# Eight-sequence attention sandwich on one core: the FFN's shifted input assembled in PSUM and normalised from there, its rounding placed behind the exps, and the first stage's loops written out

## The chip, the cores and the metric

One NeuronCore of a Trainium2 chip runs one program. The metric is device time in microseconds from the first to the last instruction as the runtime reports it, three runs, of which the median counts. The five engines are named as the profile names them: PE (TensorE matmuls), PEld (its weight loads), DVE (VectorE), ACT (ScalarE), POOL (GpSimd) and SP (SyncE, which here issues DMAs).

## What is computed

Eight sequences of 512 tokens with 128 channels go through a full-attention layer with a sandwich of layer norms (16 heads of 8 channels), and then through six layers of windowed attention (16 heads of 64 channels, window 32) and a gated FFN. The part that the change touches is the FFN's input: half of the channels are shifted by one token, then normalised.

```python
def shift_tokens(t):
    a, s = jnp.split(t, 2, -1)
    s = jnp.pad(s, ((0, 0), (1, 0), (0, 0)))[:, :-1]
    return jnp.concatenate([a, s], -1)

def ffn_layer(x, g, bln, W1, b1, W2, b2):
    mu = x.mean(-1, keepdims=True)
    var = ((x - mu) ** 2).mean(-1, keepdims=True)
    xn = (x - mu) / jnp.sqrt(var + 1e-05) * g + bln
    hg = xn @ W1 + b1
    a, gate = jnp.split(hg, 2, -1)
    return a * jax.nn.gelu(gate, approximate=False) @ W2 + b2

for i in range(DEPTH):
    x = attn_layer(shift_tokens(x), Wqkv[i], q_scale[i], k_scale[i], Wo[i]) + x
    x = ffn_layer(shift_tokens(x), ln_g[i], ln_b[i], W1[i], b1[i], W2[i], b2[i]) + x
```

## The kernel before, in words

The program has two parts, and in both every engine has its own instruction stream, written out by hand, with semaphores between them.

**First stage** (lines 60 to 570): the full attention. Each sequence is a `body(b)` of 64 steps (16 heads by 4 tiles of 128 queries). On each of the five streams the body of sequence 0 is written out, sequences 1 to 6 are the passes of a hardware loop (`Fori`, lines 225, 285, 376, 428 and 566), and sequence 7 is written out again. Of the lines that are named below, L531 on DVE takes the row maximum of a logit tile, L519 copies transposed probabilities out of PSUM, and L497 adds a sequence's residual, once for each body, in its step 13.

**Second stage** (from line 572): 48 iterations (6 layers by 8 sequences), all written out, and a shorter last pass. Iteration `it` runs the windowed attention of one sequence in 16 steps (4 tiles of 128 tokens by 4 groups of 4 heads), and the FFN of the sequence before it is laid between those steps. A step is, on PE: three matmuls into the projection bank Q0 or Q1 (L789 to L791), the scores (L811, L819), transposes of rotated q or k into bank TB (L805), transposes of the step before's probabilities into bank PB (L902), values into bank OB (L833). On DVE: squared norms `ss` (L1153), the score maximum (L1222), `nms` (L1229), the two rotary products `rot` and `t` (L1145, L1147), the copy of the transposes to `kT` or `qT` (L1164), the reciprocal `rs` (L1242) and the copy of the values `oTb` (L1255). On ACT: squares `sq` (L1021), in even steps three small instructions that end in `inv` (L1009, L1012, L1015), four exps (L1057), the copy `prT` (L1072) and in odd steps the value copy `vt` (L1003). On POOL: the multiplication of the probabilities by the reciprocals (L739) and the rotary sums (L723, L728). The next step's projection waits on PE for DVE's copy L1164 of the step before it.

The FFN's pieces sit at these steps `k` and share PSUM bank YB with the output projection `wo` (L895, in steps 2, 6, 10 and 14) and with the next sequence's own transposes:

- k = 2: DVE subtracts for the attention's low parts `xs_lo` (L1107, L1109), then PE runs `wo`.
- k = 3: PE shifts half of the channels into YB with two matmuls (L923, L925), and ACT copies the other half from X into `xs` (L1066).
- k = 4: DVE copies the shifted half into `xs` (L1180), and takes the statistics of `xs` (L68, L71); ACT computes `rstd` (L77, L79).
- k = 5: DVE normalises `xs` in place, four tiles of 128 by 128 (L1188), and PE transposes it into YB (L931).
- k = 6: ACT scales the transpose into `xnT` (L1039) and rounds it to `xn_hi` (L1042), both ahead of that step's four exps; DVE makes the remainder `xn_lo` (L1238) ahead of its reciprocal; then comes the residual `X` (L1247), for which PE's first hidden matmul (L843) waits, as it does for `xn_lo`.
- k = 7 to 9 and 12 to 14: the hidden products go on to `gel` (L1194 and L1201); k = 15 adds the result to X (L1207, once for each iteration).

The order on PE in the steps that hold `wo`, and the order on ACT in step 6, are said by these lines of before:

```python
last_mm = pe.matmul(YB[:, 0:DIM], oTb[:, p, :], wo[:, layer % 2, p * DIM:(p + 1) * DIM],
                    start=(p == 0), stop=(p == PAIRS - 1))
...
last_mm = pe.transpose(PB[0:KEYS, unit * P:(unit + 1) * P],
                       pr[:, (k + 1) % 2, unit, :], ident[:, :])
...
nc.scalar.activation(xnT[:, :], YB[:, :], ACT.Identity, bias=fw[:, FW_G + 1:FW_G + 2],
                     scale=fw[:, FW_G:FW_G + 1]).then_inc(S["xnT"], 16)
act.wait_ge(S["xnT"], base)
nc.scalar.copy(xn_p[0][:, :], xnT[:, :]).then_inc(S["xnh"], 16)
```

Of the kernel before, what the change touches and what calls it, by code (L numbers as in the profile page):

```python
# [15 lines left out]
P = 128  # L16
DIM = 128
BATCH, SEQ = 8, 512
TILES = SEQ // P
# [62 lines left out]
def build(nc, d, out):  # L82
# [3 lines left out]
    with ExitStack() as ctx:  # L86
# [76 lines left out]
        with ExitStack() as actx:  # L163
# [36 lines left out]
            with nc.Block() as block:  # L200

                @block.sync
                def _(sp):
# [21 lines left out]
                    with sp.Fori(1, BATCH) as b:  # L225
                        store(b)
# [3 lines left out]
                def _(pool):  # L230
# [54 lines left out]
                    with pool.Fori(1, BATCH - 1) as b:  # L285
                        body(b)
# [3 lines left out]
                def _(pe):  # L290
# [85 lines left out]
                    with pe.Fori(1, BATCH - 1) as b:  # L376
                        body(b)
# [4 lines left out]
                def _(act):  # L382
# [45 lines left out]
                    with act.Fori(1, BATCH - 1) as b:  # L428
                        body(b)
# [4 lines left out]
                def _(dve):  # L434
# [131 lines left out]
                    with dve.Fori(1, BATCH - 1) as b:  # L566
                        body(b)
# [24 lines left out]
            "xf sh xsd xn xnt xnT xnh xnl w1h w1l "  # L592
# [11 lines left out]
        with bctx:  # L604
# [169 lines left out]
            def _(pe):  # L774
# [73 lines left out]
                def body(it, first=False, last=False, tail=False):  # L848
                    base = STEPS * it
                    for k in range(STEPS):  # L850
# [26 lines left out]
                        if front and c % 2:  # L877
                            pe.wait_ge(S["rope"], n)
                            project_v(tt, c // 2, parity, xsT)
                        if k % 4 == 2 and not (first and t == 0) and not (tail and t > 0):  # L880
# [17 lines left out]
                        if not (first and k == 0) and not (tail and k > 0):  # L898
                            pe.wait_ge(S["pn"], base + k)
                            at_least(pe, S["pte"], base + k - 1)  # L900
                            for unit in range(4):
                                last_mm = pe.transpose(PB[0:KEYS, unit * P:(unit + 1) * P],  # L902
                                                       pr[:, (k + 1) % 2, unit, :], ident[:, :])
                            last_mm.then_inc(S["pt"], 1)
# [15 lines left out]
                        if k == 3:  # L920
                            pe.wait_ge(S["xr"], base)
                            row = TILES * ((it - 1) % BATCH)
                            pe.matmul(YB[:, 0:256], shift[:, 0, :], X[:, bass.ds(row, TILES), DIM // 2:DIM],  # L923
                                      start=True, stop=False)
                            pe.matmul(YB[:, 64:256], shift[:, 1, :], X[:, bass.ds(row, TILES - 1), DIM // 2:DIM],  # L925
                                      start=False, stop=True).then_inc(S["sh"], 16)
                        elif k == 5:
                            pe.wait_ge(S["xn"], base)
                            pe.wait_ge(S["xsd"], base)
# [57 lines left out]
            def _(act):  # L987
# [35 lines left out]
                def body(it, first=False, last=False, tail=False):  # L1023
                    base = STEPS * it
                    for k in range(STEPS):
# [10 lines left out]
                        elif k == 6 and not first:  # L1036
# [4 lines left out]
                            act.wait_ge(S["xnT"], base)  # L1041
                            nc.scalar.copy(xn_p[0][:, :], xnT[:, :]).then_inc(S["xnh"], 16)  # L1042
# [20 lines left out]
                        if k == 3 and not first:  # L1063
                            act.wait_ge(S["xr"], base)
                            xa = X[:, bass.ds(TILES * ((it - 1) % BATCH), TILES), :]
                            nc.scalar.copy(xs[:, :, 0:DIM // 2], xa[:, :, 0:DIM // 2]).then_inc(S["xf"], 16)  # L1066
# [36 lines left out]
            def _(dve):  # L1103
                def shifted_low(base):

                    dve.wait_ge(S["fxa"], base + 32)
                    dve.tensor_tensor(xs0[1][64:P, WINDOW + 1:WINDOW + SEQ], YB[64:P, 0:SEQ - 1],  # L1107
                                      xs0[0][64:P, WINDOW + 1:WINDOW + SEQ], ALU.subtract).then_inc(S["xlo"], 8)
                    dve.tensor_tensor(xs0[1][0:64, WINDOW:WINDOW + SEQ], YB[0:64, :],  # L1109
                                      xs0[0][0:64, WINDOW:WINDOW + SEQ], ALU.subtract).then_inc(S["xlo"], 8)  # L1110
# [55 lines left out]
                def between(it, k, base, first, ends):  # L1166

                    if k == 2 and not ends:
                        shifted_low(base)
# [8 lines left out]
                    if k == 4:  # L1178
                        dve.wait_ge(S["sh"], base)
                        dve.tensor_copy(xs[:, :, DIM // 2:DIM],  # L1180
                                        YB[:, 0:256].rearrange("p (t c) -> p t c", t=TILES)).then_inc(S["xsd"], 16)
                        dve.wait_ge(S["xsd"], base)
# [220 lines left out]
```

## Time and profile before

| what | value |
|---|---|
| median of three runs | 5194.15 us (5187.86 to 5210.87) |
| the profiled execution's own time | 5210.53 us |
| its span, first to last instruction | 5208.5 us |
| busy share: PE, PEld, DVE, ACT, POOL | 91%, 67%, 84%, 68%, 51% |
| granted TensorE clock, mean over the span | 0.977 |
| matmuls (MATMUL records) | 46208 |
| first stage, second stage | about 1190 us, about 4018 us |

The busy shares are averages over two stages with different limits. A busy PE is not a PE at its peak, since the ends of pipelined matmuls are modelled. The granted clock is 1.00 at 2.4 GHz and 0.50 at 1.2 GHz.

### The profile page before, as it was taken

The page shows a single profiled execution, that of the slowest core. Times are in us where ns is not written, and L with a number is a line of the kernel's source. Part 1 is how long each engine was busy: PE and PEld are TensorE (multiplying, and loading weights), DVE is VectorE, ACT ScalarE, POOL GpSimd, SP SyncE. Part 2 cuts the span into 40 slices and gives each one's busy share as a digit, 9 for nine tenths or more (in the row PEclk, how much of TensorE's full clock was granted, in tenths as well). Part 3 has the DMA queues.
Part 4 walks back from the last instruction along what each step waited for, and adds up shares of the span by engine and source line. Part 5 has one row for each costly group of instructions (what it writes and reads, how often), then busy time and mean ns, then how long its engine had stood idle before and what let it go on. Part 6 is the DMA issues. An engine that isn't in the chain of part 4 may idle for free. (4 is left out here: it accounts for less than half of the span.)

```text
span 5208.5 us, 133222 instructions
## 1 busy us (share of the span) xinstructions
PE 4746.6 (91%) x46208; PEld 3477.9 (67%) x46208; DVE 4354.3 (84%) x9905; ACT 3552.7 (68%) x11154; POOL 2674.4 (51%) x2522
## 2 busy tenths in 40 slices
PE   7999999997999899999999999999999999999996
PEld 4666666665667676676767667676766767666665
DVE  7888887887888888888888888888888888888886
ACT  3444444446777777777777777777777777777774
POOL 5555555555555555555555555555555555555452
PEclk9999999999999999999999999999999999999997
DMA  1000000002111111111111111111111111111111
GB/s 46 3 3 3 3 3 1 2 3 56 45 40 43 42 53 40 45 45 40 44 49 45 40 44 45 48 45 43 44 42 51 42 43 45 40 49 45 40 43 52
DMA packets 106093, 188.73 MB, mean 36 GB/s; under 512 B 20064, under 2 KB 26976, under 8 KB 105056
## 3 DMA queue, kind: packets, MB, share of 16 engines
q1 hardware_dynamic: 105440, 180.50, 13.1%
q8 instruction: 352, 5.77, 0.5%
q14 instruction: 301, 2.47, 0.2%
HBM read 25.23 MB, written 4.19 MB: 6 GB/s over the span
## 5 line engine op out<-in xcount | busy, mean ns | idle before, releaser
L1057 ACT ACTIVATE pr<-SB,nms,inv 128x96 f32<-128x96 f32 x3072 | 1281.1, 427 | 414.5 <-DVE nms L1229 411.6
L739 POOL TENSOR_TENSOR pr<-pr,rs 128x384 f32<-128x384 f32 x768 | 634.9, 827 | 1718.2 <-DVE rs L1242 1718.2
L723 POOL TENSOR_TENSOR rot<-rot,t 128x512 f32<-128x512 f32 x768 | 1009.4, 1314 | 5.8 <-DVE t L1147 5.8
L1021 ACT ACTIVATE sq<-Q 128x512 f32<-128x512 f32 x768 | 459.3, 598 | 407.8 <-PE Q L791 390.9
L789 PE MATMUL Q<-whi,xs_hi 128*128 128x512 f32 x1152 | 549.3, 477 | 204.9 <-DVE kT L1164 200.1
L1057 ACT ACTIVATION_READ_ACCUMULATOR pr<-SB,nms,inv 128x1 f32 x3072 | 610.7, 199 | 0.0
L1222 DVE TENSOR_REDUCE SB<-SB 128x4 f32<-128x384 f32 x768 | 429.3, 559 | 213.0 <-PE SB L819 211.4
L1145 DVE TENSOR_TENSOR rot<-Q,tab 128x512 f32<-128x512 f32 x768 | 530.9, 691 | 24.5 <-ACT sq L1021 22.7
L833 PE MATMUL OB<-prT,v 96*64 96x64 f32 x12288 | 528.6, 229 | 0.6 <-issue 0.6
L350 PE MATMUL OB<-probsT,vg 128*128 128x512 f32 x1024 | 526.8, 597 | 0.0
L1147 DVE TENSOR_TENSOR t<-Q,tab 128x512 f32<-128x512 f32 x768 | 522.2, 680 | 0.0
L1153 DVE TENSOR_REDUCE ss<-sq 128x8 f32<-128x512 f32 x768 | 518.6, 675 | 0.0
L833 PEld LDWEIGHTS OB<-prT,v 96*64 96x64 f32 x12288 | 422.4, 138 | 142.1 <-issue 142.1
L805 PE MATMUL TB<-ident,rot 128*128 128x128 f32 x3072 | 515.1, 291 | 2.1 <-POOL rot L728 2.1
L728 POOL TENSOR_TENSOR rot<-rot,inv 128x512 f32<-128x512 f32 x384 | 400.4, 1043 | 185.8 <-ACT inv L1015 184.4
L902 PE MATMUL PB<-ident,pr 128*96 128x128 f32 x3072 | 465.2, 274 | 2.6 <-POOL pr L739 2.6
L791 PE MATMUL Q<-wlo,xs_hi 128*128 128x512 f32 x1152 | 459.6, 399 | 0.0
L790 PE MATMUL Q<-whi,xs_lo 128*128 128x512 f32 x1152 | 458.8, 398 | 0.0
L1072 ACT COPY prT<-PB 96x512 f32<-96x512 f32 x720 | 421.6, 586 | 50.0 <-PE PB L902 43.8
L895 PE MATMUL YB<-wo,oTb 128*128 128x128 f32 x3072 | 409.8, 290 | 44.8 <-issue 44.3
L819 PE MATMUL SB<-kT,qT 64*64 64x96 f32 x12288 | 438.6, 259 | 0.0
L895 PEld LDWEIGHTS YB<-wo,oTb 128*128 128x128 f32 x3072 | 385.1, 204 | 67.5 <-issue 66.8
(147 smaller groups left out, 10056.2 us busy)
## 6 DMA issues: line engine op xcount, KB each, us to landing
v<-vt SPq DMA_DIRECT2D x384, 192.0 KB, 2.6
v<-vt SPq DMA_DIRECT2D x384, 128.0 KB, 2.4
v<-vt SPq DMA_DIRECT2D x288, 64.0 KB, 1.9
stage<-in_next SPq DMA_DIRECT2D x47, 224.0 KB, 3.0
v<-vz SPq DMA_DIRECT2D x96, 64.0 KB, 1.9
fw<-in_fw SPq DMA_DIRECT2D x6, 537.0 KB, 4.3
wo<-in_wo SPq DMA_DIRECT2D x6, 512.0 KB, 5.2
x_scratch<-x1s SPq DMA_DIRECT2D x8, 256.0 KB, 2.0
```

The source lines that it names most:

```text
L350: pe.matmul(OB[:, :], vg[:, h % 2, j, :], probsT[:, h % 2, j, :], start=(h == 0 and j == 0), stop=(h == -1 and j == TILES - 1)).then_inc(s ...
L723: pool.tensor_tensor(rot[:, c, :], rot[:, c, :], t2[:, c % 2, :], ALU.add).then_inc(S["rot0"], 1)
L739: pool.tensor_tensor(pr[:, k % 2, :, :], pr[:, k % 2, :, :], rs[:, k % 2, :].unsqueeze(2).to_broadcast([P, 4, KEYS]), ALU.mult).then_inc(S ...
L789: pe.matmul(dst, hi, whi[:, cols], start=True, stop=False)
L805: last = pe.transpose(TB[:, j * P:(j + 1) * P], rot[:, c, j * P:(j + 1) * P], ident[:, :])
L833: last = pe.matmul(OB[rows, j * P + qb * QB:j * P + (qb + 1) * QB], v[:, t % 2, qb, lo:lo + HD], prT[:, ring, unit * P + 64 * qb:unit * P ...
L895: last_mm = pe.matmul(YB[:, 0:DIM], oTb[:, p, :], wo[:, layer % 2, p * DIM:(p + 1) * DIM], start=(p == 0), stop=(p == PAIRS - 1))
L902: last_mm = pe.transpose(PB[0:KEYS, unit * P:(unit + 1) * P], pr[:, (k + 1) % 2, unit, :], ident[:, :])
L1057: nc.scalar.activation(pr[:, k % 2, unit, :], SH[:, h, j * KEYS:(j + 1) * KEYS], ACT.Exp, bias=nms[:, k % 2, unit:unit + 1], scale=inv[:, ...
L1145: dve.tensor_tensor(rot[:, c, :].rearrange("p (h e) -> p h e", e=HD), heads, cos.to_broadcast([P, 8, HD]), ALU.mult)
L1147: dve.tensor_tensor(t2[:, c % 2, :].rearrange("p (h w e) -> p h w e", w=2, e=HD // 2), halves, sin.to_broadcast([P, 8, HD]).rearrange("p h ...
L1153: dve.tensor_reduce(ss[:, c, :], sq[:, c % 2, :].rearrange("p (h e) -> p h e", e=HD), AX_X, ALU.add).then_inc(S["ss"], 1)
```

## The change

Five things are done.

1. The loops over sequences 1 to 6 of the first stage are written out on SP, POOL, PE, ACT and DVE.
2. In step 3 PE makes the whole shifted input in YB, with a third matmul (identity by the unshifted half, 256 columns), so that the copies L1066 on ACT and L1180 on DVE and their semaphores go. The statistics (step 4) and the normalisation (step 5) read YB, and the latter writes `xs`.
3. In step 6 ACT's rounding to `xn_hi` is behind the four exps, and DVE's `xn_lo` behind the reciprocal.
4. The transposes of the probabilities into PB stand ahead of `wo` on PE.
5. Of the two halves of `xs_lo` the first is made in step 1 and waits for the first half of its input alone; the second stays in step 2.

```diff
-                    with pe.Fori(1, BATCH - 1) as b:
+                    for b in range(1, BATCH - 1):
                         body(b)
...
+                        if not (first and k == 0) and not (tail and k > 0):
+                            pe.wait_ge(S["pn"], base + k)
+                            at_least(pe, S["pte"], base + k - 1)
+                            for unit in range(4):
+                                last_mm = pe.transpose(PB[0:KEYS, unit * P:(unit + 1) * P],
+                                                       pr[:, (k + 1) % 2, unit, :], ident[:, :])
+                            last_mm.then_inc(S["pt"], 1)
                         if k % 4 == 2 and not (first and t == 0) and not (tail and t > 0):
...
-                            pe.matmul(YB[:, 0:256], shift[:, 0, :], X[:, bass.ds(row, TILES), DIM // 2:DIM],
+                            y = YB[:, :].rearrange("p (t c) -> p t c", t=TILES)
+                            pe.matmul(y[:, :, 0:DIM // 2], ident[:, :], X[:, bass.ds(row, TILES), 0:DIM // 2],
+                                      start=True, stop=True)
+                            pe.matmul(y[:, :, DIM // 2:DIM], shift[:, 0, :], X[:, bass.ds(row, TILES), DIM // 2:DIM],
                                       start=True, stop=False)
-                            pe.matmul(YB[:, 64:256], shift[:, 1, :], X[:, bass.ds(row, TILES - 1), DIM // 2:DIM],
+                            pe.matmul(y[:, 1:TILES, DIM // 2:DIM], shift[:, 1, :],
+                                      X[:, bass.ds(row, TILES - 1), DIM // 2:DIM],
                                       start=False, stop=True).then_inc(S["sh"], 16)
                         elif k == 5:
                             pe.wait_ge(S["xn"], base)
-                            pe.wait_ge(S["xsd"], base)
...
-                            act.wait_ge(S["xnT"], base)
-                            nc.scalar.copy(xn_p[0][:, :], xnT[:, :]).then_inc(S["xnh"], 16)
...
-                        if k == 3 and not first:
-                            act.wait_ge(S["xr"], base)
-                            xa = X[:, bass.ds(TILES * ((it - 1) % BATCH), TILES), :]
-                            nc.scalar.copy(xs[:, :, 0:DIM // 2], xa[:, :, 0:DIM // 2]).then_inc(S["xf"], 16)
+                        if k == 6 and not first:
+                            act.wait_ge(S["xnT"], base)
+                            nc.scalar.copy(xn_p[0][:, :], xnT[:, :]).then_inc(S["xnh"], 16)
...
-                    if k == 2 and not ends:
-                        shifted_low(base)
+                    if k in (1, 2) and not ends:
+                        shifted_low(base, k - 1)
...
-                        dve.tensor_copy(xs[:, :, DIM // 2:DIM],
-                                        YB[:, 0:256].rearrange("p (t c) -> p t c", t=TILES)).then_inc(S["xsd"], 16)
-                        dve.wait_ge(S["xsd"], base)
-                        dve.wait_ge(S["xf"], base)
-                        layernorm_stats(dve, lambda j: xs[:, j, :], stats, mv, ln_f[0], ln_f[1], base - 16, 16)
+                        layernorm_stats(dve, lambda j: YB[:, j * DIM:(j + 1) * DIM], stats, mv, ln_f[0], ln_f[1],
+                                        base - 16, 16)
...
-                            dve.tensor_scalar(xs[:, j, :], xs[:, j, :], mv[:, j, 0:1], rstd[:, j:j + 1],
+                            dve.tensor_scalar(xs[:, j, :], YB[:, j * DIM:(j + 1) * DIM], mv[:, j, 0:1], rstd[:, j:j + 1],
                                               ALU.subtract, ALU.mult).then_inc(S["xn"], 4)
...
+                        if not tail:
+                            dve.wait_ge(S["exp"], 4 * (base + k + 1))
+                            dve.reciprocal(rs[:, k % 2, :], sums_b[:, k % 2, :]).then_inc(S["rec"], 1)
                         if k == 6 and not first:
                             dve.wait_ge(S["xnh"], base)
                             dve.tensor_tensor(xn_p[1][:, :], xnT[:, :], xn_p[0][:, :],
                                               ALU.subtract).then_inc(S["xnl"], 16)
-                        if not tail:
-                            dve.wait_ge(S["exp"], 4 * (base + k + 1))
-                            dve.reciprocal(rs[:, k % 2, :], sums_b[:, k % 2, :]).then_inc(S["rec"], 1)
```

What this does to the order is seen at three places, in the new file's own line numbers. The first is PE from the end of step 2 into step 4 of an iteration; the bank names are as above, `X` is the residual stream, `ident` the identity and `shift` the shift matrices. Before, from step 2's transposes to its values, and from step 3's values to step 4's projection:

```order
L805 MATMUL TB<-ident,rot 128x128 x4
L895 MATMUL YB<-wo,oTb 128x128 x8
L902 MATMUL PB<-ident,pr 96x128 x4
L833 MATMUL OB<-prT,v 64x64 x8
...
L923 MATMUL YB<-X,shift 128x256
L925 MATMUL YB<-X,shift 128x192
L789 MATMUL Q<-whi,xs_hi 128x512
```

Now the same two pieces:

```order
L805 MATMUL TB<-ident,rot 128x128 x4
L884 MATMUL PB<-ident,pr 96x128 x4
L902 MATMUL YB<-wo,oTb 128x128 x8
L833 MATMUL OB<-prT,v 64x64 x8
...
L924 MATMUL YB<-X,ident 128x4x64
L926 MATMUL YB<-X,shift 128x4x64
L928 MATMUL YB<-X,shift 128x3x64
L789 MATMUL Q<-whi,xs_hi 128x512
```

The four transposes into PB have changed places with the eight matmuls of `wo`, and one matmul more stands between step 3's values and step 4's projection.

The second place is DVE in step 6, from the copy of the transposes to the next step's norms. Before:

```order
L1164 COPY qT<-TB 128x512
L1238 TENSOR_TENSOR xn_lo<-xnT,xn_hi 128x512
L1242 RECIPROCAL rs<-sums_b 128x4
L1247 TENSOR_TENSOR X<-YB,X 128x128
L1255 COPY oTb<-OB 128x256
```

Now:

```order
L1166 COPY qT<-TB 128x512
L1237 RECIPROCAL rs<-sums_b 128x4
L1240 TENSOR_TENSOR xn_lo<-xnT,xn_hi 128x512
L1246 TENSOR_TENSOR X<-YB,X 128x128
L1254 COPY oTb<-OB 128x256
```

The remainder `xn_lo` stands between the reciprocal and the residual instead of ahead of both.

The third place is ACT in step 6, from the last of the small instructions to the copy of the probabilities. Before:

```order
L1015 ACTIVATE inv<-lg,log_scale 128x16
L1039 ACTIVATE xnT<-YB,fw 128x512
L1042 CAST xn_hi<-xnT 128x512
L1057 ACTIVATE pr,sums_b<-SB,nms,inv 128x96 x4
L1072 COPY prT<-PB 96x512
```

Now:

```order
L1018 ACTIVATE inv<-lg,log_scale 128x16
L1042 ACTIVATE xnT<-YB,fw 128x512
L1058 ACTIVATE pr,sums_b<-SB,nms,inv 128x96 x4
L1066 CAST xn_hi<-xnT 128x512
L1072 COPY prT<-PB 96x512
```

The cast has gone from one side of the four exps to the other.

## Rows read from the trace of the kernel before

**Rows 1.** The page's head: span and instruction count of the profiled execution.
```profile
span 5208.5 us, 133222 instructions
```
**Rows 2.** One line's instructions, L1207, up to 5160 us: min/median/max ns, first and last start.
```profile
L1207 DVE TENSOR_TENSOR X<-YB,X x47: 690/692/693, 1354.9 to 5148.9; 128x512 f32<-128x512 f32 x47
```
**Rows 3.** Busy time by stretch: length, engines, granted clock (PEclk), DMA share, GB/s.
```profile
2272.63:2297.50 24.87, 21.09 (x257) 15.80 (x256) 23.12 (x58) 18.42 (x64) 12.40 (x12) 1.00 0.13 33
2297.50:2311.20 13.70, 13.25 (x115) 10.43 (x116) 9.29 (x22) 8.28 (x27) 5.32 (x5) 0.75 0.12 31
2352.09:2433.67 81.58, 74.20 (x863) 56.29 (x864) 70.32 (x160) 62.67 (x205) 42.50 (x41) 1.00 0.17 43
```
**Rows 4.** Timeline of DVE at a loop's turn: start, us, instruction, idle before.
```profile
315.55 0.69 DVE L519 COPY probsT<-TB 128x512 f32<-128x512 f32 x1 [4.93 <-issue]
```
**Rows 5.** One line's instructions, L497: 195 to 930 us, then 920 to 1070 us.
```profile
L497 DVE TENSOR_TENSOR x1s<-ys,X x6: 679/682/684, 201.2 to 924.0; 128x512 f32<-128x512 f32 x6
...
L497 DVE TENSOR_TENSOR x1s<-ys,X x2: 682/682/682, 924.0 to 1064.8; 128x512 f32<-128x512 f32 x2
```
**Rows 6.** Timeline of DVE in step 1 of one iteration.
```profile
2358.43 0.69 DVE L1145 TENSOR_TENSOR rot<-Q,tab 128x512 f32<-128x512 f32 x1 [0.40 <-ACT sq L1021]
```
**Rows 7.** Timeline of PE in steps 2 to 4 of the same iteration.
```profile
2362.84 2.02 PE L895 MATMUL YB<-wo,oTb 128*128 128x128 f32 x16 [0.24 <-issue]
...
2369.75 0.70 PE L923 MATMUL YB<-X,shift 128*128 128x256 f32 x2
2370.29 0.49 PE L925 MATMUL YB<-X,shift 128*128 128x192 f32 x2
2370.48 0.53 PE L789 MATMUL Q<-whi,xs_hi 128*128 128x512 f32 x1
```
**Rows 8.** Timeline of ACT and of DVE in step 4.
```profile
2373.49 0.20 ACT L79 ACTIVATE rstd<-log_var 128x4 f32<-128x4 f32 x1
...
2373.49 0.16 DVE L1229 TENSOR_TENSOR nms<-SB,inv 128x4 f32<-128x4 f32 x1
```
**Rows 9.** Timeline of POOL and of DVE in step 5.
```profile
2376.52 1.28 POOL L723 TENSOR_TENSOR rot<-rot,t 128x512 f32<-128x512 f32 x1
...
2376.48 2.17 DVE L1188 TENSOR_SCALAR xs<-xs,mv,rstd 128x128 f32<-128x128 f32 x4
```
**Rows 10.** Lines of DVE that read PSUM, over the whole span: min/median/max ns.
```profile
L1194 DVE TENSOR_SCALAR gel<-YB,fw x144: 735/744/752, 1314.0 to 5182.5; 128x512 f32<-128x512 f32 x96, 85x512 f32<-85x512 f32 x48
...
L1247 DVE TENSOR_TENSOR X<-YB,X x192: 261/276/293, 1235.7 to 5161.5; 128x128 f32<-128x128 f32 x192
...
L1180 DVE COPY xs<-YB x48: 412/414/424, 1294.4 to 5163.3; 128x256 f32<-128x256 f32 x48
```
**Rows 11.** Timeline of PE, then of ACT, DVE and POOL, in step 6.
```profile
2381.21 0.50 PE L789 MATMUL Q<-whi,xs_hi 128*128 128x512 f32 x1 [1.85 <-DVE kT L1164]
...
2384.58 2.02 PE L895 MATMUL YB<-wo,oTb 128*128 128x128 f32 x16 [1.14 <-issue]
...
2387.58 0.50 PE L843 MATMUL YB<-xn_hi,w_hi 128*128 128x512 f32 x1
...
2384.57 0.62 ACT L1042 CAST xn_hi<-xnT 128x512 fp32r<-128x512 f32 x1
2385.09 0.42 ACT L1057 ACTIVATE pr<-SB,nms,inv 128x96 f32<-128x96 f32 x1
...
2386.88 0.18 DVE L1242 RECIPROCAL rs<-sums_b 128x4 f32<-128x4 f32 x1 [0.77 <-ACT pr L1057]
...
2387.14 0.83 POOL L739 TENSOR_TENSOR pr<-pr,rs 128x384 f32<-128x384 f32 x1 [2.15 <-DVE rs L1242]
```
**Rows 12.** Timeline of DVE and POOL at a subtraction L469; then L1238 over the span: min/median/max.
```profile
262.58 1.56 DVE L469 TENSOR_TENSOR kA_lo<-kf,kA_hi 128x512 f32 x1
...
262.06 1.54 POOL L248 TENSOR_TENSOR qg_lo<-qf,qg_hi 128x512 fp32r<-128x512 f32 x1
...
L1238 DVE TENSOR_TENSOR xn_lo<-xnT,xn_hi x48: 678/679/691, 1309.1 to 5172.8; 128x512 fp32r<-128x512 f32 x48
```

More of the change, by code:

```diff
@@ L224, in _ @@
                     store(0)
-                    with sp.Fori(1, BATCH) as b:
+                    for b in range(1, BATCH):
                         store(b)
@@ L284, in _ @@
                     body(0, first=True)
-                    with pool.Fori(1, BATCH - 1) as b:
+                    for b in range(1, BATCH - 1):
                         body(b)
@@ L375, in _ @@
                     pe.wait_ge(s_later, A_CONSTS)
-                    with pe.Fori(1, BATCH - 1) as b:
+                    for b in range(1, BATCH - 1):
                         body(b)
@@ L427, in _ @@
                     body(0, first=True)
-                    with act.Fori(1, BATCH - 1) as b:
+                    for b in range(1, BATCH - 1):
                         body(b)
@@ L565, in _ @@
                     body(0, first=True)
-                    with dve.Fori(1, BATCH - 1) as b:
+                    for b in range(1, BATCH - 1):
                         body(b)
@@ L590, in build @@
             "av oev wo xr "
-            "xf sh xsd xn xnt xnT xnh xnl w1h w1l "
+            "sh xn xnt xnT xnh xnl w1h w1l "
             "gate ge act aa u w2 xw "
@@ L897, in body @@
                             last_mm.then_inc(S["wo"], 4)
[L898 to L904, printed above, removed]
                         if not (first and k < 2) and not (tail and k > 1):
@@ L1103, in _, with shifted_low @@
             def _(dve):
[L1104 to L1110, printed above, removed]
+                def shifted_low(base, part):
+                    dve.wait_ge(S["fxa"], base + 24 + 8 * part)
+                    if part == 0:
+                        dve.tensor_tensor(xs0[1][64:P, WINDOW + 1:WINDOW + SEQ], YB[64:P, 0:SEQ - 1],
+                                          xs0[0][64:P, WINDOW + 1:WINDOW + SEQ], ALU.subtract).then_inc(S["xlo"], 8)
+                    else:
+                        dve.tensor_tensor(xs0[1][0:64, WINDOW:WINDOW + SEQ], YB[0:64, :],
+                                          xs0[0][0:64, WINDOW:WINDOW + SEQ], ALU.subtract).then_inc(S["xlo"], 8)
                 def split_high(it):
@@ L1283, in _ @@
                 dve.wait_ge(S["ones"], 7)
-                shifted_low(-16)
+                shifted_low(-16, 0)
+                shifted_low(-16, 1)
                 for c in range(4):
```

## The prediction

> **What bounds the kernel now.** I read the page's head first: a span of 5208.5 us [rows 1], 2.0 under the execution's own 5210.53. The sum below is made against 5210.5; that execution is 16 us above the median of 5194.15, and the three runs spread by 23. About 0.5% (26 us) is what a measurement of this kernel can tell from no change.
>
> Then the stages. In the first, one line that runs once a sequence gives the length of a body: the six starts from 201.2 to 924.0 are five bodies with a loop's turn behind each, 722.8 us, or 144.56 each; the next body, from 924.0 to 1064.8, has no turn and takes 140.8 [rows 5]. At a turn DVE stands for 4.93 us on nothing but issue [rows 4].
>
> In the second stage one line that runs once an iteration gives the pace: 46 steps from 1354.9 to 5148.9 [rows 2] are 82.48 us each. An iteration at full clock takes 81.58, with PE busy for 74.20 and DVE for 70.32 [rows 3]. So PE is nearest to its limit, and what counts is where it stands. The timelines of that iteration show the main stands: 1.85 us at the projection of step 6, which waits for DVE's copy `kT`, and 1.14 ahead of that step's `wo` [rows 11]. In another iteration the clock was 1.00 up to 2297.50 and 0.75 in the next 13.70 us, which are its steps 6 and 7 [rows 3]: half of that stretch ran at 1.2 GHz, behind the stand in front of step 6.
>
> **The change part by part.** *The loops.* Five turns go: 722.8 − 5 × 140.8 = **−18.8 us**. The two outer bodies are written out already, and the turn-free one is the price that I use. Nothing else lies on that path: all five streams have their loop over the same sequences.
>
> *Steps 1 to 3.* Half of `xs_lo`, 511 columns, goes into step 1: on DVE about the 0.69 of the rotary product there, ahead of which 0.40 stood idle behind ACT's squares [rows 6], so that product comes at most 0.29 later. Against it, the transposes into PB fill the 0.24 that PE stood ahead of `wo` [rows 7]. Ends +0.29 and −0.24; I take 0, as the two lie in one chain. The same swap in steps 10 and 14 I cost at nothing: `wo` is later by four short transposes, and its reader `X` on DVE stands ahead of `oTb` alone; without that cover it is 0.2 a step.
>
> *Steps 3 and 4.* A third matmul of 256 columns comes in front of step 4's projection. The nearest row is the first shift, 0.54 from its start to the next start; the other, at 192 columns, gives 0.19 [rows 7]. Against it the copies on ACT and on DVE go, the latter 0.414 [rows 10]. But step 4's exps wait for two things level with each other: ACT's small chain ends at 2373.69 and DVE's `nms` at 2373.65 [rows 8]. ACT's chain hangs on that projection. So DVE's 0.41 buys nothing while PE's 0.54 passes whole: **+0.54** an iteration (ends 0.19 and 0.54; the upper, as the new one has the same 256 columns).
>
> *Step 5.* The four normalisations took 2.17 us; they started 0.04 ahead of a POOL addition of 1.28, and what follows its end is 0.85 [rows 9]. So the first was held for POOL. DVE's lines that read PSUM aren't: 144 of `gel`'s first line lie between 735 and 752 ns [rows 10], though POOL is busy for 42.50 of 81.58 us [rows 3]. From PSUM I reckon 0.33 each: 744 ns at 512 columns, less 384 columns at 1.08 ns, the slope between 276 ns at 128 and 414 at 256 [rows 10]. Four are 1.32, **−0.85**. Ends: 0.276 each (−1.07) and 0.414 each (−0.51). PE's transposes and DVE's `kT` behind them move up alike, and the 1.85 at step 6 becomes 1.00.
>
> Two rules bear on this. The Trainium skill (Advanced Engine Details and Errata, VectorE Performance Modes) says that VectorE's two-port mode wants source and destination in SBUF and shares its second port with GpSimd, so that they block each other; by it the stall goes, as in the sum. The Trainium skill (VectorE: DVE Perf Modes, the section on the TRN2 errata) speaks against the step: it gives a fixed 58 cycles to an instruction from SBUF and 120 to one from PSUM. By that, as an estimate, four pay 62 cycles more at 0.96 GHz, 0.26 an iteration or 12 us in all, and the time would be 5170; the 276 ns from PSUM at 128 columns show no such surplus, and the rest of the sum doesn't rest on it.
>
> *Steps 6 and 7.* ACT's cast of 0.62 began at 2384.57 and goes behind the exps, which began at 2385.09 [rows 11]. They come up by 0.52 at least; I take 0.70, since they need not wait for the end of the scaling before them as the cast did, and ACT's exps began 0.10 ahead of the cast's end. DVE's reciprocal, which waited for them and ended at 2387.06, then ends near 2386.36; POOL's multiplication, which waited 2.15 for it and started 0.08 behind it [rows 11], lies from 2386.44 to 2387.27 with its 0.83. The exps end near 2386.1, the cast near 2386.65, and `xn_lo` wants to start there. It reads two SBUF inputs. A subtraction of the same shape that began inside a POOL instruction took 1.56 and ended 0.54 after that instruction did, while `xn_lo` in its old place, ahead of POOL's multiplication, never took over 0.691 [rows 12]. Now it falls into that multiplication. Held until POOL ends and then needing 0.54, it ends near 2387.8. Queued behind it on DVE are the residual `X`, for which PE's hidden matmul waits as it does for `xn_lo`, and `oTb`. `X` takes 0.276, so the hidden matmul starts near 2388.05 instead of 2387.58 [rows 11]: **+0.47**. Not held it would be +0.01; with exps only 0.52 earlier, +0.65. I take the middle one, as the overlap follows from the starts. The 0.5 that the transposes into PB fill of the 1.14 in front of `wo` is lost in it.
>
> *Sum of an iteration:* 0 + 0.54 − 0.85 + 0.47 = +0.16, times 47 = **+7.5 us**. Taken alone, the second stage's edits are about even.
>
> *The clock.* The mean iteration is 82.48 − 81.58 = 0.90 over the undisturbed one; 46 times that is 41.3 us lost, most of it to stretches at 1.2 GHz. They stand behind the longest stand of PE in the iteration. With 1.00 in place of 1.85 none that I found in step 6 is longer than the 1.14 that is borne today at full clock. I expect the falls to go: **−41.3**. Ends: nothing, and all.
>
> *Sum:* 5210.5 − 18.8 + 7.5 − 41.3 = 5157.9, **5158 us**; 0.7% under the median. I don't scale it to the median, since a run with fewer falls has less of them to lose and comes out at the same place.
>
> **The rivals.**
>
> *B, the falls stay.* The same stand is in every iteration, also in those that keep full clock [rows 3, 11], so it is not alone in causing them; the new order may make other stands, at step 4 or ahead of the hidden matmul. Then 5158 + 41.3 = 5199. Chance 0.13.
>
> *C, `xn_lo` isn't held*, because POOL's multiplication has moved up as far or begins late enough: 0.46 × 47 = 21.6 less, 5136. Chance 0.10.
>
> *D, the written-out loops bring nothing.* The change would not do what it says if the streams, now six bodies longer, stood at issue elsewhere. Bodies 0 and 7 are written out and the second takes 140.8 [rows 5], which speaks against it. 5158 + 18.8 = 5177. Chance 0.04.
>
> *F, small PSUM readers are dear:* the four normalisations at 0.414 without any gain from fewer columns, 0.34 more each iteration: 5158 + 16 = 5174. Chance 0.04.
>
> *E, slower.* The normalisation still writes `xs` in SBUF and takes its two scalars, mean and `rstd`, from there. If that is what has to wait for POOL, step 5 saves nothing, the stand of 1.85 and its falls stay, and the added matmul and the held `xn_lo` remain: +1.01 × 47 = 47.5, and 5210.5 − 18.8 + 47.5 = 5239. It decides from a saving in step 5 under 0.40, below which the time passes 5220. For it: no row has two scalars and a PSUM source. Against it: `gel`'s line writes SBUF with a scalar from there and is never held [rows 10]. Chance 0.07.
>
> **How the numbers follow.** My forecast A, with a spread of its own from 5122 to 5183 by the ends above, has 0.62, and 5158 is its time. The range runs from 5122, which holds C, to 5200, which takes in B, D and F; it leaves out E and some of the edges. Faster than 5168.2, 0.5% under the median, are C and about five sixths of A: 0.62. Within 0.5% are B, D, F and the rest of A: 0.30. Slower than 5220.1 is E, with a little of B: 0.08.
>
> **What would show it.** In the first stage, starts of the once-a-sequence line 140.8 apart throughout and no stand on issue on DVE. In step 5, four normalisations in about 1.3 us with none held, and a projection of step 6 that stands for about 1.0. In step 4, the projection 0.54 later behind three matmuls, and exps that wait for ACT's `inv` alone. In step 6, `xn_lo` at about 1.1 us instead of 0.68, ending 0.54 behind POOL's multiplication, and the hidden matmul behind it. In the second stage, iterations of about 81.7 us and a granted clock of 1.00. Wrong it would be if the first normalisation still takes over 1 us, if the clock still falls in the same steps, or if an iteration at full clock is longer than 82.2 or shorter than 81.1.

## The result, and the profile after

Four runs of the change have a median of 5145.28 us (5143.47 to 5146.43) against 5202.51 (5187.86 to 5216.38) before: a ratio of 0.9886, 95% interval 0.986 to 0.9912. The forecast was 5158, within 5122 to 5200. The profiled span is 5143.3 against 5208.5 [rows 1], 65.2 less. The same lines as before split that, for the change: L1206, once an iteration of the second stage; L497, once a sequence of the first, up to 930 us; and one iteration by engine, clock behind the five of them.

```profile
L1206 DVE TENSOR_TENSOR X<-YB,X x47: 690/692/693, 1338.7 to 5085.2; 128x512 f32<-128x512 f32 x47
```
```profile
L497 DVE TENSOR_TENSOR x1s<-ys,X x6: 679/680/682, 201.1 to 910.5; 128x512 f32<-128x512 f32 x6
```
```profile
2316.73:2398.11 81.38, 74.38 (x866) 56.90 (x865) 70.01 (x159) 61.82 (x203) 42.95 (x41) 1.00 0.17 43
```

The first L1206 comes 16.2 us earlier than L1207 did [rows 2], which is the first stage's share. From there to the last one the change takes 3746.4 us where the kernel before took 3794.0, 47.6 less: the mean iteration is 81.44 instead of 82.48. An iteration at full clock takes 81.38 instead of 81.58 [rows 3]. The other 0.84 of a mean iteration is clock: in the clock records the second stage fell to 1.2 GHz 26 times before, in as many of its 46 iterations, and once now. The remaining 1.4 us lie behind the last iteration.

Where the 0.20 of an undisturbed iteration comes from is read off one line that runs in every step, DVE's reciprocal, counted from the residual that begins the iteration. First the kernel before, then the change; the reciprocals are those of steps 3 to 7, that of step 6 before being in [rows 11].

```profile
2347.99 0.69 DVE L1207 TENSOR_TENSOR X<-YB,X 128x512 f32<-128x512 f32 x1 [2.18 <-PE YB L959]
...
2370.14 0.18 DVE L1242 RECIPROCAL rs<-sums_b 128x4 f32<-128x4 f32 x1
2375.48 0.18 DVE L1242 RECIPROCAL rs<-sums_b 128x4 f32<-128x4 f32 x1
2381.15 0.18 DVE L1242 RECIPROCAL rs<-sums_b 128x4 f32<-128x4 f32 x1
...
2392.57 0.18 DVE L1242 RECIPROCAL rs<-sums_b 128x4 f32<-128x4 f32 x1
```
```profile
2316.73 0.69 DVE L1206 TENSOR_TENSOR X<-YB,X 128x512 f32<-128x512 f32 x1 [2.17 <-PE YB L962]
...
2338.81 0.18 DVE L1237 RECIPROCAL rs<-sums_b 128x4 f32<-128x4 f32 x1
2344.37 0.18 DVE L1237 RECIPROCAL rs<-sums_b 128x4 f32<-128x4 f32 x1 [0.47 <-ACT pr L1058]
2349.22 0.18 DVE L1237 RECIPROCAL rs<-sums_b 128x4 f32<-128x4 f32 x1
2354.23 0.18 DVE L1237 RECIPROCAL rs<-sums_b 128x4 f32<-128x4 f32 x1 [0.64 <-ACT pr L1058]
2361.11 0.18 DVE L1237 RECIPROCAL rs<-sums_b 128x4 f32<-128x4 f32 x1
```

Against before they stand at −0.07 in step 3, +0.15 in step 4, −0.67 in step 5, −1.39 in step 6 and −0.20 in step 7, and −0.20 is kept to the end. So step by step: steps 1 to 3 gave 0.07, step 4 lost 0.22, step 5 gave 0.82, and between steps 5 and 7 0.47 was lost again.

Step 5 of that iteration, DVE and POOL:

```profile
2345.37 1.36 DVE L1187 TENSOR_SCALAR xs<-YB,mv,rstd 128x128 f32<-128x128 f32 x4
```
```profile
2345.41 1.28 POOL L723 TENSOR_TENSOR rot<-rot,t 128x512 f32<-128x512 f32 x1
```

POOL's addition lies over the four normalisations as before [rows 9], but they take 1.36 instead of 2.17. In step 6 it is the other way round:

```profile
2354.81 1.05 DVE L1240 TENSOR_TENSOR xn_lo<-xnT,xn_hi 128x512 fp32r<-128x512 f32 x1 [0.40 <-ACT xn_hi L1066]
2355.78 0.28 DVE L1246 TENSOR_TENSOR X<-YB,X 128x128 f32<-128x128 f32 x1
```
```profile
2354.49 0.83 POOL L739 TENSOR_TENSOR pr<-pr,rs 128x384 f32<-128x384 f32 x1 [1.43 <-DVE rs L1237]
```
```profile
2349.28 0.50 PE L789 MATMUL Q<-whi,xs_hi 128*128 128x512 f32 x1 [1.13 <-DVE kT L1166]
...
2352.65 2.02 PE L902 MATMUL YB<-wo,oTb 128*128 128x128 f32 x16 [0.70 <-issue]
...
2356.12 0.50 PE L843 MATMUL YB<-xn_hi,w_hi 128*128 128x512 f32 x1 [0.83 <-DVE X L1246]
```

`xn_lo` took 1.05 (before 0.68) and ended at 2355.86, 0.54 behind POOL's multiplication; the residual behind it let the hidden matmul go only then. PE's stands of 1.85 and 1.14 [rows 11] have become 1.13 and 0.70, with a new one of 0.83.

### The profile page after: what moved, and what is told of

Same layout as the page of the kernel before. It is cut to its first block and busy times, and to the rows that moved or that the text cites. A ratio compares the mean times of both kernels' runs of the same rounds, so it can differ in the third digit from the quotient of the medians.

```text
span 5143.3 us, 131687 instructions
## 1 busy us (share of the span) xinstructions
PE 4691.1 (91%) x46304; PEld 3458.3 (67%) x46304; DVE 4340.6 (84%) x9857; ACT 3513.8 (68%) x11106; POOL 2698.4 (52%) x2522
## 5 line engine op out<-in xcount | busy, mean ns | idle before, releaser
L723 POOL TENSOR_TENSOR rot<-rot,t 128x512 f32<-128x512 f32 x768 | 1031.3, 1343 | 5.2 <-DVE t L1149 5.2
L902 PE MATMUL YB<-wo,oTb 128*128 128x128 f32 x3072 | 380.1, 277 | 33.9 <-issue 33.4
L407 ACT ACTIVATE probsA<-SB,nmx 128x512 f32<-128x512 f32 x256 | 176.1, 688 | 327.4 <-DVE nmx L531 327.3
```

What stands on the lines that cost most here:

```text
L723: pool.tensor_tensor(rot[:, c, :], rot[:, c, :], t2[:, c % 2, :], ALU.add).then_inc(S["rot0"], 1)
```

## The experiments

Twelve kernels were run, each timed against the kernel before on the same chip; 5145 below is the change. The pace is that of the mean iteration, first to 47th residual of the run's trace by 46; falls are falls of the clock in that stretch, with their length in all, from the clock records.

| run | us | ratio to before, interval | pace, us | falls |
|---|---|---|---|---|
| before (first comparison) | 5202.5 |  | 82.48 | 26, 147 us |
| the change | 5145.3 | 0.986 to 0.9912 | 81.44 | 1, 3 us |
| loops_only | 5193.2 | 0.9973 to 0.9993 | 82.41 | 25, 137 us |
| no_psum_source | 5176.7 | 0.9936 to 0.9969 | 82.05 | 28, 99 us |
| no_third_matmul | 5126.6 | 0.984 to 0.9872 | 81.01 | 1, 3 us |
| old_step6 | 5108.3 | 0.9807 to 0.984 | 80.68 | 0 |
| sbuf_source | 5187.5 | 0.994 to 0.9973 | 82.38 | 32, 113 us |
| stand_filled | 5169.9 | 0.991 to 0.9943 | 81.59 | 0 |
| old_step6_wo_first | 5124.9 | 0.9821 to 0.9854 | 80.96 | 0 |
| old_step6_early_projection | 5016.5 | 0.9613 to 0.9645 | 78.77 | 0 |
| copy_back | 5146.1 | 0.9871 to 0.9904 | 81.44 | 1, 3 us |
| low_part_whole | 5127.4 | 0.9838 to 0.9871 | 81.08 | 0 |
| before_early_projection | 5103.1 | 0.9789 to 0.9822 | 80.20 | 1, 3 us |
| three_edits_back | 5027.4 | 0.9622 to 0.9654 | 79.00 | 0 |

The medians of the kernel before lay between 5202 and 5216 in these comparisons, so a few microseconds between two rows say little by themselves; the pace of an iteration at full clock is steadier, and "full clock" below means the median of the iterations that hold no fall.

**The loops alone.** The change's first five edits of the diff (`with pe.Fori(1, BATCH - 1) as b:` to `for b in range(1, BATCH - 1):` on each stream), on the kernel before.

> The kernel before with the first stage's loops written out and nothing else. The prediction's step: five turns at 3.76 us, 18.8 us less than before, about 5184 from a median near 5202. From the trace of the change, where a body without a fall of the clock takes 140.65 and falls remain: 2.95 a turn, 14.8 less, about 5188. Rival: the streams stand at issue elsewhere, and it is 0 to 5 less. The second stage keeps its pace, about 82.5 a mean iteration, with its 20-odd falls of the clock.

5193.2 against 5203.8, 10.5 less (4 to 14 by the interval). In its trace the first stage ends 16.0 earlier and a body in which the clock stays up takes 140.65; the second stage has its 25 falls. So a turn costs 143.6 − 140.65 = 2.95 and not the 3.76 of the prediction, which had taken the mean of five bodies, of which two held a fall of the clock.

**Without the PSUM source.** Part 2 undone:

```diff
-                            pe.matmul(y[:, :, 0:DIM // 2], ident[:, :], X[:, bass.ds(row, TILES), 0:DIM // 2],
-                                      start=True, stop=True)
...
-                            dve.tensor_scalar(xs[:, j, :], YB[:, j * DIM:(j + 1) * DIM], mv[:, j, 0:1], rstd[:, j:j + 1],
+                            dve.tensor_scalar(xs[:, j, :], xs[:, j, :], mv[:, j, 0:1], rstd[:, j:j + 1],
```

> The change with its second part undone: two shift matmuls, both copies into xs, statistics and normalisation in SBUF. Theory (the hold for POOL in step 5 makes PE's long stand, and that stand the clock's falls): the first normalisation takes 1.4 us again, an undisturbed iteration is longer by 0.82 - 0.22 = 0.60, 28 us, and the falls come back for some 35: 5145 + 28 + 35 = 5208. Rival (the falls went for another reason, such as the transposes ahead of wo): 5145 + 28 = 5173, and the clock stays at full speed. Rival (SBUF normalisation isn't held in the new order): 5145 or less.

31 more than the change, near the rival's 5173, though what the theory said came back: PE's stand of 1.85, and 28 falls. The first row is that stand; the others are the iteration that holds it, without a fall, and a later one with a fall of 3.4 us:

```profile
1779.48 0.50 PE L789 MATMUL Q<-whi,xs_hi 128*128 128x512 f32 x1 [1.85 <-DVE kT L1167]
```
```profile
1746.34:1828.31 81.97, 74.06 (x864) 56.50 (x863) 71.05 (x160) 62.32 (x204) 42.95 (x41) 1.00 0.17 43
3635.40:3717.38 81.98, 75.41 (x864) 57.92 (x863) 71.05 (x160) 62.32 (x204) 42.93 (x41) 0.98 0.17 43
```

At full clock an iteration takes 81.97, 0.59 over the change's 81.38 and as the theory had it (0.60). But the mean is only 0.08 over that: all 28 falls cost about 4 us together, not 35. What a fall costs hangs on when in the iteration it begins. In the kernel before, nine of 3.4 us that began at 33.1 or 33.2 us cost 0.67 each, and sixteen of 6.8 us cost 2.2 each; here two at 33.2 and 33.3 cost 0.7, six up to 33.9 cost 0.3, and the nineteen that began at 34.0 or later cost nothing (median 81.97). Behind that point PE stands here for `wo` and for the hidden matmul as in the change (0.70 and 0.83), so that slower matmuls may have filled idle time; that reading wasn't tested.

**The source alone.** The third matmul and the statistics stay; only where the normalisation reads changes. To keep that free of races ACT copies the input first:

```diff
+                        if k == 4 and not first:
+                            act.wait_ge(S["sh"], base)
+                            nc.scalar.copy(xs[:, :, :], YB[:, :].rearrange("p (t c) -> p t c", t=TILES)).then_inc(S["xf"], 16)
...
-                            dve.tensor_scalar(xs[:, j, :], YB[:, j * DIM:(j + 1) * DIM], mv[:, j, 0:1], rstd[:, j:j + 1],
+                            dve.tensor_scalar(xs[:, j, :], xs[:, j, :], mv[:, j, 0:1], rstd[:, j:j + 1],
```

> The change, with ACT copying the whole shifted input from PSUM into xs behind step 4's exps and step 5 normalising xs in place in SBUF; the third matmul and the statistics from PSUM stay. Theory (a normalisation from SBUF is held by POOL's addition, one from PSUM isn't): the four take about 2.2 us again, 0.8 x 47 = 38 more than 5145, and 10 to 35 more for falls of the clock that come back: 5193 to 5218. Rival (it was the copies on DVE's path, not the hold, that the change saved in step 5): the four stay near 1.3 and the time near 5145 to 5150, the copy lying in ACT's idle time.

5187.5, 42 more than the change and a little under the 5193 to 5218 of the theory. About 40 of the 42 is there at full clock: an iteration takes 82.24, and the reciprocals show it lost in step 5, while that of step 4 stands as in the change, so ACT's added copy costs nothing there. The stand of 1.85 and 32 falls are back too, but most of them begin late in the sense above, and together they cost some 6 us. Step 5 in its trace, DVE, then POOL, then the line over the whole span (min/median/max):

```profile
2441.91 2.18 DVE L1191 TENSOR_SCALAR xs<-xs,mv,rstd 128x128 f32<-128x128 f32 x4
```
```profile
2441.96 1.29 POOL L723 TENSOR_TENSOR rot<-rot,t 128x512 f32<-128x512 f32 x1
```
```profile
L1191 DVE TENSOR_SCALAR xs<-xs,mv,rstd x192: 332/334/1419, 1287.1 to 5151.2; 128x128 f32<-128x128 f32 x192
```
```profile
L1187 DVE TENSOR_SCALAR xs<-YB,mv,rstd x192: 397/402/409, 1285.8 to 5104.3; 128x128 f32<-128x128 f32 x192
```

The last row is the change's. From SBUF one normalisation in four is held, up to 1419 ns, and 2.18 us are back; from PSUM none of 192 took over 409, with the same scalars from SBUF and the same target there. So the hold hangs on the tensor that is read, and rival E of the prediction is out. When neither is held, PSUM costs 402 − 334 = 68 ns more, so the prediction's remark that no such surplus shows was wrong; it lies within the 0.33 from start to start that it had reckoned with (1.36 for four). The Trainium skill (VectorE: DVE Perf Modes, the section on the TRN2 errata) has a fixed 120 cycles from PSUM and 58 from SBUF; the 62 between them, 65 ns at 0.96 GHz as an estimate, come near the 68 at this width. As a fixed price it doesn't hold here: at 512 columns the change's trace has 487 ns from SBUF (L527, `probsA`, median of 512) and 746 from PSUM (L1193, `gel`), 259 more for the same kind of instruction. The surplus is about 0.5 ns a column at both widths.

**The clock.** On the kernel before, two matmuls are added in the last part of PE's long stand; their result is overwritten.

```diff
+                        if k == 6 and not first and front:
+                            pe.wait_ge(S["rope"], n)
+                            for _ in range(2):
+                                pe.matmul(UNIT[c][:, :], xs1[0][:, WINDOW + (t + 1) * P:WINDOW + (t + 2) * P],
+                                          whi[:, bass.ds(3 * INNER * (layer_of(it) % 2) + 512, 512)],
+                                          start=True, stop=True)
```

> The kernel before with two extra matmuls of PE in each iteration, in the last part of its stand of 1.85 us ahead of step 6's projection; their result is overwritten by that projection. Theory (the clock falls because PE stands too long there): work is added and the time gets less, since half or more of the 26 falls of the second stage go: 5204 to between 5165 and 5185, while an iteration at full clock stays at 81.6. Rival (the falls have another cause): the same 5204, or 0.1 to 0.3 an iteration more.

5169.9 against 5208.3: work was added and 38 us went. The 46 iterations of its trace, where the rest of the kernel is as before:

```profile
1355.43:5108.56 3753.13, 3436.62 (x39728) 2600.21 (x39727) 3227.56 (x7300) 2878.24 (x9373) 1960.31 (x1891) 1.00 0.17 44
```

3753.13 is 81.59 each, the undisturbed pace of before, with a granted clock of 1.00 where the same stretch of the kernel before had 0.98. The stand of 1.14 ahead of `wo` was left as it was and did no harm. Of the stand 1.25 is left ahead of the two matmuls. So in the kernel before, the falls and their price of 38 us hang on the stand of 1.85. It isn't enough for a fall by itself, as 20 of the 46 iterations of before have it and keep full clock. The table bears it out: the four kernels in which it is whole (before, loops_only, no_psum_source, sbuf_source) fell 25 times or more, the others at most once. For the price the runs say something else: in no_psum_source, with the stand whole and the other parts of the change in, the falls cost about 4 us. So shortening the stand is one way to most of the 38, and the other parts together are another; which of them makes the falls cheap wasn't tested.

**The third matmul.** Left out, its two lines of the diff deleted; half of the FFN's input is then not computed.

> The change without the third matmul of step 3, so the unshifted half of the FFN's input is whatever the bank held: this leaves out that part of the computation. The prediction's step (its 0.54 passes whole): 47 x 0.54 = 25 less than 5145, 5120. The revised reading of the two traces (0.43 on PE, of which 0.22 reached the step's end, since ACT's chain had waited for DVE before): 47 x 0.22 = 10 less, 5135, with what is late in its place DVE's own chain in step 4.

18.7 less, neither 25 nor 10: an iteration is 0.43 shorter, so in the change the matmul passes whole, at 0.43. The reading that the copies had given back the rest was then tested by itself, with the copy back on DVE:

```diff
+                        dve.tensor_copy(xs[:, :, DIM // 2:DIM],
+                                        YB[:, :].rearrange("p (t c) -> p t c", t=TILES)[:, :, DIM // 2:DIM]).then_inc(S["xsd"], 16)
+                        dve.wait_ge(S["xsd"], base)
```

> The change with DVE's copy of 256 columns from PSUM into xs put back ahead of the statistics of step 4; nothing reads it, and the statistics and the normalisation still read PSUM. The prediction's step (that copy bought nothing, since ACT's chain was late anyway): 5145, within 3. The reading of the runs so far (the third matmul costs its full 0.43, yet step 4 lost only 0.22, so the copies gave back 0.21): 47 x 0.21 = 10 more, 5155, and not over 0.41 x 47 = 19 more.

5146.1: the copy is free, as the prediction had it. Both hold, because step 4's exps wait for the later of two chains. The reciprocal of step 4 stands, against before, at −0.09 with both copies and two matmuls (no_psum_source), at −0.29 with no copy and two matmuls (no_third_matmul), at +0.14 with no copy and three, and at +0.15 with DVE's copy and three. With two matmuls DVE's side is late by 0.20 and the copies count; with three PE and ACT are late and DVE's copy doesn't.

**Step 6.** The two moves of part 3 undone:

```diff
+                            act.wait_ge(S["xnT"], base)
+                            nc.scalar.copy(xn_p[0][:, :], xnT[:, :]).then_inc(S["xnh"], 16)
...
-                        if k == 6 and not first:
-                            act.wait_ge(S["xnT"], base)
-                            nc.scalar.copy(xn_p[0][:, :], xnT[:, :]).then_inc(S["xnh"], 16)
```

(and on DVE `xn_lo` ahead of the reciprocal).

> The change with its third part undone: ACT's cast ahead of the exps and xn_lo ahead of the reciprocal. Theory (xn_lo in its new place is held by POOL's multiplication and X behind it makes PE late): xn_lo takes 0.69 again in place of 1.05, the hidden matmul starts 0.47 earlier, 22 us less than 5145: 5123. Rival (the later reciprocal, by 0.7, makes something of step 7 late instead): 5145 to 5155.

37 less than the change, more than the 22 forecast: 0.76 an iteration. The change had lost 0.47 in these steps, of which the hold is 0.37 (1.05 for 0.68) and the rest, by the rows of the result, the later start of `xn_lo`; it had also missed 0.28 that the transposes into PB would have saved ahead of `wo`. That 0.28 was taken apart by putting `wo` first again on top of old_step6:

> The run old_step6 with the fourth part undone as well: wo ahead of the transposes into PB again. Theory (with the old step 6 the swap fills 0.28 of the stand ahead of wo there, and with the new one nothing): 47 x 0.28 = 13 more than 5108, 5121, and a few us more if falls of the clock come back behind the longer stand. Rival (the prediction's reading: the swap gives 0.24 in step 2 and nothing in step 6): 11 more, with the difference in step 2 instead. Rival: it is neutral, 5108.

5124.9, 16.5 more, 0.28 an iteration, all of it between the reciprocals of steps 6 and 7 (at full clock from −0.67 to −0.95 against before with the transposes first, from −0.67 to −0.67 without). Step 2 is the same in both, so there the swap buys nothing beside the split.

**The split of `xs_lo`.** Part 5 undone, both halves in step 2:

```diff
-                    if k in (1, 2) and not ends:
-                        shifted_low(base, k - 1)
+                    if k == 2 and not ends:
+                        shifted_low(base, 0)
+                        shifted_low(base, 1)
```

> The change with its fifth part undone: both halves of xs_lo in step 2. The prediction's step (the first half costs up to 0.29 in step 1, and what PE gains from the swap is 0.24): without the split the 0.24 is left, 11 less, 5134. Rival by the trace, where the half in step 1 makes that step's reciprocal 0.49 later and step 2 makes up for it all (-0.16 and -0.07 in steps 2 and 3): between 5141 and 5149. Rival on the other side: step 2, with both halves again, is late by more than that, 5150 to 5160.

17.9 less than the change, more than the 11 of the prediction's step. The reciprocal of step 3 stands at −0.44 against before instead of −0.07. With the swap in place, then, the split cost 0.37.

**An earlier projection.** The traces show PE at rest for DVE's copy `kT` or `qT` ahead of projections that don't read it; the wait stands there for the scores behind them. On old_step6:

```diff
-                        if not tail:
-
-                            pe.wait_ge(S["tev"], base + 4 * t + 2 * (c // 2) + 2)
...
                         if not tail:
+                            pe.wait_ge(S["tev"], base + 4 * t + 2 * (c // 2) + 2)
                             at_least(pe, S["exp"], 4 * (base + k))
```

> The run old_step6 with one edit on PE: a step's projection stands ahead of the wait for DVE's copy of the transposes, so that only the scores wait for it. Five projections of an iteration stand for that copy, 0.38, 1.24, 1.13, 0.82 and 0.24 us; each can start up to 0.6 earlier, after the rotary products. Theory (PE's stands bound the iteration): 1 to 2 us less an iteration, 5108 to between 5015 and 5060. Rival (DVE's own chain bounds those steps, so the scores come no earlier): 5095 to 5108.

5016.5, 92 less than old_step6 and the best of all. PE in its step 6 now waits for the rotary product, 0.60 ahead of the copy:

```profile
2305.49 0.50 PE L789 MATMUL Q<-whi,xs_hi 128*128 128x512 f32 x1 [0.46 <-DVE t L1146]
...
2306.30 0.34 PE L811 MATMUL SB<-mask_b,ident_b 128*128 128x192 bf16 x2
```

The same edit alone on the kernel before:

> The kernel before with the projection of each step ahead of PE's wait for the copy of the transposes, and nothing of the change. Theory (it shortens PE's stands and keeps the clock up, whatever the change): an iteration 1.5 to 2 us shorter, 70 to 94, and the 35 to 41 of the falls go: 5205 to between 5070 and 5100, below the change's 5145. Rival (the gain needs the change's shorter step 5): 20 to 40 less, 5165 to 5185.

5103.1, just above the 5070 to 5100 expected: 1.4 an iteration and all falls but one gone, though stands of 1.25 and 1.47 are still there, each longer than any in an undisturbed iteration of the change: so one line moved gives more than the whole change (5145). Last, the split undone on top of the best:

> The run old_step6_early_projection with both halves of xs_lo in step 2 again. If the 0.37 an iteration that the split cost in the change is still on the path: 47 x 0.37 = 17 less than 5017, 5000. Rival (the earlier projection has already covered it, since step 1 has slack on PE there): 5010 to 5020.

5027.4, 11 more, where 17 less or nothing was expected. Against the kernel before, the two intervals overlap; what decides is the pace, 0.23 longer in iterations that hold no fall: the reciprocal of step 1 comes 0.49 earlier, that of step 2 0.35 later. What cost 0.36 by the pace in the change's order is worth 0.23 once the projection is early.

## Why the prediction held, and where its steps failed

The time, 5158, was 13 too high, less than the change's distance from before; direction and range held. By its own steps:

- **The loops, −18.8:** too large. The first stage gave 16.2 in the traces and 10.5 on the medians when done alone. The price of a turn was taken from bodies that also held falls of the clock, and falls stayed: in the change three of the same five bodies hold one. DVE's L519, ahead of which 24.2 us stood at issue before, waits for PE alone now, so rival D is out.
- **Steps 1 to 3, 0:** measured −0.07, out of two terms that were both off. Step 3's reciprocal stands at −0.44 with the swap alone (low_part_whole), at −0.09 with the split alone (old_step6_wo_first) and at −0.07 with both: the swap was worth 0.44 where 0.24 was read off PE's stand, and the split on top of it cost 0.37 where 0.29 was the most. That the sum of the two came out near the 0 taken is luck.
- **Step 4, +0.54:** measured +0.22. This step failed, in "PE's 0.54 passes whole". The matmul took 0.43, and in the kernel before the two chains were not level. ACT, before:

```profile
2372.80 0.31 ACT L1015 ACTIVATE inv<-lg,log_scale 128x16 f32<-128x16 f32 x1
2373.10 0.30 ACT L77 ACTIVATE log_var<-mv,eps 128x4 f32<-128x4 f32 x1
...
2373.68 0.43 ACT L1057 ACTIVATE pr<-SB,nms,inv 128x96 f32<-128x96 f32 x1
```

and after:

```profile
2341.89 0.31 ACT L1018 ACTIVATE inv<-lg,log_scale 128x16 f32<-128x16 f32 x1
2342.11 0.28 ACT L77 ACTIVATE log_var<-mv,eps 128x4 f32<-128x4 f32 x1
2342.48 0.20 ACT L79 ACTIVATE rstd<-log_var 128x4 f32<-128x4 f32 x1
2342.59 0.41 ACT L1058 ACTIVATE pr<-SB,nms,inv 128x96 f32<-128x96 f32 x1
```

  From `inv` to the exps it took 0.88 before and takes 0.70: in the chain that looked late by itself ACT had waited twice for DVE, 0.18 in all, each time by under 0.1, too little for the timeline to name it. DVE's row of before shows what for the first time:

```profile
2372.62 0.38 DVE L71 BATCH_NORM_AGGREGATE mv<-stats 128x2 f32<-128x6 f32 x4
```

  `mv` ended at 2373.00, 0.10 ahead of `log_var`, and `nms` [rows 8] at 2373.65, just ahead of the exps. So about that much of the matmul was covered.
- **Step 5, −0.85:** measured −0.82; the mechanism is shown by sbuf_source. The stand of 1.85 became 1.13, where 1.00 was forecast.
- **Steps 6 and 7, +0.47:** measured +0.47, with `xn_lo` at 1.05 and its end 0.54 behind POOL's, as forecast. What was lost besides, the 0.28 of the swap, is shown by old_step6_wo_first; the prediction had said 0.5.
- **The clock, −41.3:** about −38. Rival B is out. That a shorter stand takes the falls away is shown by stand_filled on the kernel before. That the 38 needed it is not: in no_psum_source the other parts alone leave 28 falls that cost 4. Why the falls there and in sbuf_source are mostly shorter and begin later than before, with the same stand of 1.85, stays open.

By the traces the sum missed by 12.6: the loops gave 2.6 less than forecast, the clock 2.9 less, the undisturbed iterations 16.7 more (−9.2 instead of +7.5, of which step 4 is 0.32 × 47 = 15 and steps 1 to 3 are 3), and the end 1.4 more. That 5158 lies within 13 us is thus in part luck: the sum was built on undisturbed iterations that get longer, and they got shorter, while the loops and the clock gave less than they were down for.

## What to carry to other kernels

A wait belongs directly ahead of the instruction that needs it. Here one wait stood ahead of three matmuls that could have run, and moving it was worth more than five edits that dealt with what came before it. And price an instruction on one of two chains that meet by both chains' own ends, without the waits that they have on each other: "level" in a timeline can be one waiting for the other. What an edit costs then changes its sign with the order around it, as the split of `xs_lo` did; so undo parts one at a time, and again in the best version. Last, a fall of the clock has no fixed price: here one of 3.4 us cost 0.67 or nothing, by where in the iteration it began.

## What the hardware showed that was not expected

Two matmuls of no use in each iteration made the kernel 38 us faster, since the granted clock stayed at 1.00. A normalisation on VectorE that reads an SBUF tensor was held for a whole POOL instruction, and none of 192 that read PSUM was, at a price of 68 ns for 128 columns; the hold also reaches the subtraction of two SBUF tensors (1.05 for 0.68). The Trainium skill's sentence that the two engines block each other over the second port (Advanced Engine Details and Errata, VectorE Performance Modes) agrees with the first, 1419 ns for 334.
